# A fused attention and expert stage: a three-deep schedule over half blocks, turned one-hots loaded from memory, and the experts' last layer on fp32 operands

## What was changed

The change does four things. The products of a tile are spread over up to 77 half blocks, so that a step holds the edges of tile s + 2, the norms of tile s + 1 and the experts of tile s; norms and experts have semaphores, buffers and one pair of PSUM banks each. The turned one-hots are made once in the convolution stage (five blocks in one operation per graph), stored, and loaded per graph in the last stage. The experts' last layer takes its input and weight as fp32 in one matmul in place of three on fp16 pairs, so the second layer's output is written once by ScalarE and not split, and the weights Wo are loaded as they are. A product of the experts waits for each of its two banks by itself. The core of the diff:

```diff
@@ the schedule @@
-WHEN = {"attnT": 4, "o": 6, "up_0": 9, "up_1": 10, "down": 13, "rowsT": 16, "route": 18, "l1_0": 18, "l1_1": 19, "mixT": 20,
-        "l2_0": 21, "l1_2": 22, "l2_1": 23, "l3_0": 24, "bo_0": 24}
-for _n, _x in enumerate(CHAIN[6:]):
-    WHEN[_x] = 25 + _n * 14 // 18
+HALVES = 2 * BS
+LAYERS = {x: HALVES + n * 37 // len(CHAIN) for n, x in enumerate(CHAIN)}
+PE_AT = {"attnT": 4, "o": 8, "up_0": 20, "up_1": 23, "down_0": 28, "down_1": 29, "rowsT": 35, "route": 39,
+         "mixT": 44, "bo_0": 45, "bo_1": 46, **LAYERS}
+ACT_AT = {"attnT": 5, "o": 9, "gn_std": 13, "gn_hi": 17, "up_0": 21, "up_1": 24, "ln_std": 32, "rowsT": 36, "mix_exp": 41,
+          "mixT": 45, **{x: n + 1 for x, n in LAYERS.items() if x[:2] != "l3"}}
+DVE_AT = {"attnT": 6, "g_stats": 10, "g_sums": 12, "g_scale": 14, "g_out": 16, "g_low": 18, "x_bias": 21, "x1": 30, "r_stats": 31,
+          "r_out": 33, "rowsT": 37, "logit": 40, "mix": 42, "mixT": 46, "bo_0": 47, "bo_1": 48,
+          **{x: n + 1 for x, n in LAYERS.items() if x[:2] == "l3"}}
+POOL_AT = {"up_0": 22, "up_1": 25, **{x: n + 2 for x, n in LAYERS.items() if x[:2] == "l1"}}
...
-            schedule(None, lambda b, h: edges_step(0, b, h), None, late)
-            with eng.Fori(0, NS - 2) as i:
-                schedule(i, lambda b, h: edges_step(i + 1, b, h), product, late)
-            schedule(NS - 2, lambda b, h: edges_step(NS - 1, b, h), product, late)
+            body(0, None, None)
+            body(1, 0, None)
+            with eng.Fori(0, NS - 3) as i:
+                body(i + 2, i + 1, i)
+            body(NS - 1, NS - 2, NS - 3)
             for b in range(2):
                 for half in range(2):
                     edges_step(NS, b, half)
-            schedule(NS - 1, None, product, late)
+            body(None, NS - 1, NS - 2)
+            body(None, None, NS - 1)
@@ PSUM banks @@
-        pair = [t["psum"][:, 4:6, :], t["psum"][:, 6:8, :], t["psum"][:, 0:1, :]]
-        for n, x in enumerate(CHAIN):
-            PAIR[x] = n % 2
+        norm_bank, expert_bank, mix_bank = t["psum"][:, 6:8, :], t["psum"][:, 4:6, :], t["psum"][:, 0, :]
@@ TensorE: one wait per bank @@
+                    def free(bank):
+                        if last is None:
+                            if bank == 0:
+                                st = DV.norms if p in NORMS else DV.experts
+                                e.wait_ge(st.sem, st.before(s))
+                        elif p not in CHAIN:
+                            if bank == 0 and last in TAKEN:
+                                wait(*TAKEN[last])
+                        elif last[:2] == "l3":
+                            wait(DV, f"{last}_add{bank}")
+                        else:
+                            wait(AC, f"{last}_{bank}")
@@ TensorE: the last layer @@
-                        wait(DV, f"l2_{ex}_lo1")
+                        wait(AC, f"l2_{ex}_1")
                         for g in range(TG):
+                            if g % 2 == 0:
+                                free(g // 2)
                             for k in range(KC):
-                                m = parts3(bk[0:GN, g // 2, (g % 2) * D:(g % 2 + 1) * D],
-                                           lambda pa: parts_of(f"l2_{ex}")[:, pa, k, g * GN:(g + 1) * GN],
-                                           lambda pw: we[:, ex, 2, k, pw, :], k == 0, k == KC - 1)
+                                m = e.matmul(bk[0:GN, g // 2, (g % 2) * D:(g % 2 + 1) * D],
+                                             wide_of(f"l2_{ex}")[:, k, g * GN:(g + 1) * GN], w3(ex)[:, k, :],
+                                             start=(k == 0), stop=(k == KC - 1))
@@ ScalarE and VectorE: the second layer's output @@
-                            v.activation(wide_of(p)[:, m], bk[:, m, 0:TT], ACT.Relu, scale=scale, bias=bias)
-                            v.activation(parts_of(p)[:, 0, m], bk[:, m, 0:TT], ACT.Relu, scale=scale, bias=bias).then_inc(AC.sem, 1)
+                            i = v.activation(wide_of(p)[:, m], bk[:, m, 0:TT], ACT.Relu, scale=scale, bias=bias)
+                            if p[:2] != "l2":
+                                i = v.activation(parts_of(p)[:, 0, m], bk[:, m, 0:TT], ACT.Relu, scale=scale, bias=bias)
+                            inc(i)
-                    elif p[:2] == "l2":
-                        for m in range(KC):
-                            wait(AC, f"{p}_{m}")
-                            inc(v.tensor_tensor(parts_of(p)[:, 1, m], wide_of(p)[:, m], parts_of(p)[:, 0, m], ALU.subtract))
@@ convolution stage, VectorE, once per graph @@
+                def turn_hot(graph, g):
+                    v.wait_ge(loc_loaded[g % 2], 8 * (graph - g % 2 + 2))
+                    v.wait_ge(kvo_free, graph + 1)
+                    v.tensor_scalar(turned[g % 2][:], locb[g % 2][:], t["nid"][0:GN, :], None, ALU.is_equal
+                                    ).then_inc(turned_ready, 1)
@@ last stage, loads per graph @@
-                    sp.dma_start(locb[k % 2][:], row(t["lrow"][bass.ds(graph * BPG * WIN, BPG * WIN)], 128)
-                                 ).then_inc(loc_loaded[k % 2], 16)
                     for part in range(2):
+                        sp.dma_start(hotT[k % 2][64 * part:64 * part + BN],
+                                     t["hotT"][bass.ds(graph * GN, GN), :].rearrange("(j p) e -> p j e", p=BN)
+                                     ).then_inc(q_loaded[k % 2], 16)
@@ weight preparation @@
+                    if n < NX:
+                        sp.dma_start(k["w3"](n), a["Wo"][n].rearrange("(k p) o -> p k o", p=128)).then_inc(last_loaded, 16)
```

More of the change, by code:

```diff
@@ L181, in prologue @@
         off = sb("off", [HB, 2], F32)
-        nodei = sb("nodei", [128, 2], I32)
+        nodei = sb("nodei", [128, 3], I32)
+        nodef = sb("nodef", [128, 2], F32)
         ioti = sb("ioti", [128, GBIN], I32)
@@ L685, in conv_fast @@
         qo = [sb(f"qo{k}", [GN, 2, D], F16) for k in range(2)]
+        locb = [sb(f"loc_rows{k}", [GN, WIN], F16) for k in range(2)]
+        turned = [sb(f"turned_hot{k}", [GN, WIN], F16) for k in range(2)]
+        loc_loaded = [sem(f"loc_rows_loaded{k}") for k in range(2)]
+        turned_ready = sem("turned_hot_ready")
         q_low, sync_ticks = sem("q_low"), sem("sync_ticks")
@@ L716, in _, with load_loc, store_graph @@
                     sp.dma_start(bias[:, k * D:(k + 1) * D], row(a[f"{n}_bias"], GN)).then_inc(lb, 16)
-                with sp.Fori(0, NG // 2) as i:
-                    for g in range(2):
[L719 to L725, removed]
+                lrow = t["lrow"].rearrange("(w e) -> w e", e=WIN)
+                def load_loc(graph, k):
+                    sp.dma_start(locb[k][:], lrow[bass.ds(graph * BPG, BPG), :].unsqueeze(1).broadcast_to([BPG, BN, WIN])
+                                 ).then_inc(loc_loaded[k], 16)
+                def store_graph(graph, k, more):
+                    sp.wait_ge(kv_ready, graph + 1 + C_RING)
+                    sp.dma_start(t["kv"][bass.ds(graph * GN, GN), :], kvo[k][:]).then_inc(stored, 16)
+                    sp.wait_ge(q_low, graph + 1)
+                    sp.sem_inc(sync_ticks)
+                    sp.dma_start(t["qt"][bass.ds(graph * GN, GN), :, :], qo[k][:]).then_inc(stored, 16)
+                    sp.wait_ge(turned_ready, graph + 1)
+                    sp.sem_inc(sync_ticks)
+                    sp.dma_start(t["hotT"][bass.ds(graph * GN, GN), :], turned[k][:]).then_inc(stored, 16)
+                    if more:
+                        load_loc(graph + 2, k)
+                    sp.wait_ge(stored, 48 * (graph + 1))
+                    sp.sem_inc(kvo_free)
+                for k in range(2):
+                    load_loc(k, k)
+                with sp.Fori(0, NG // 2 - 1) as i:
+                    for g in range(2):
+                        store_graph(2 * i + g, g, True)
+                for graph in range(NG - 2, NG):
+                    store_graph(graph, graph % 2, False)
             @block.gpsimd
@@ new lines @@
+ACT_OF.update({"attnT": ["attnT_hi"], "o": ["o_out"], "rowsT": ["rowsT_hi"], "mixT": ["mixT_hi"]})
+DVE_OF = {x: halves(x, "add") if x[:2] == "l3" else [x] for x in in_order(DVE_AT)}
+DVE_OF.update({"attnT": ["attnT_lo"], "g_stats": ["gn_st"], "g_sums": ["gn_mv", "gn_a", "gn_b", "gn_c", "gn_d"],
+               "g_scale": ["gn_e", "gn_f", "gn_g", "gn_h"], "g_out": ["gn_out"], "g_low": ["gn_lo"],
+               "r_stats": ["ln_st", "ln_mv"], "r_out": ["ln_rstd", "ln_out"], "rowsT": ["rowsT_lo"],
+               "logit": ["logit", "lmax", "lsub"], "mix": ["lsum", "lrec", "mix"], "mixT": ["mixT_lo", "mix_d"],
+               "bo_0": ["bo_0_add1"], "bo_1": ["bo_1_add1"]})
@@ new lines, with __init__, of, at @@
+POOL_OF = {x: halves(x, "lo") for x in in_order(POOL_AT)}
+class Both:
+    def __init__(self, sems, of):
+        self.norms = Steps(sems[0], [x for p in of if p in NORMS for x in of[p]])
```

(150 more changed lines are left out.)

248 lines of the change are left out of this document (122 added, 126 removed).

## The computation

```python
hn = graph_norm(layernorm(x))
Q, K, V = (relu(segment_sum((hn @ W[r])[etype, src], dst) + bias) for q, k, v)
score = exp(clip(sum(K[src] * Q[dst], -1) / sqrt(32), -10, 10))
attn  = segment_sum(score * V[src], dst) / (segment_sum(score, dst) + 1e-6)
h2 = graph_norm(attn @ O_w + O_b)
x  = x + relu(h2 @ ffn1_w + ffn1_b) @ ffn2_w + ffn2_b
y  = layernorm(x)
w  = softmax(mean(y) @ Wr + br)          # per row, 8 experts
h  = relu(bn(y @ W1[e] + b1));  h = relu(bn(h @ W2[e] + b2))
x  = x + sum_e w[e] * (h @ Wo[e] + bo[e])
```

## The kernel as it stood

| what | before |
| --- | --- |
| median of 3 runs | 2986.58 us |
| profiled execution, its own time | 2985.93 us |
| its span | 2982.9 us |
| mean granted clock of TensorE | 0.903 |
| busy: TensorE, VectorE, ScalarE, GpSimd | 2393.2, 1723.5, 1016.1, 1916.6 us |
| DMA | 416.19 MB, mean 140 GB/s |

### One profiled run, no edit

One profiled execution on the slowest core, in us unless ns is written; L12 is line 12 of the kernel. 1 busy time (PEld: TensorE's weight loads), 2 busy tenths in 40 slices (PEclk: granted clock), 3 DMA queues, 4 the chain that ended last, 5 costly groups with the idle time before them and its releaser, 6 DMA issues.

```text
span 2982.9 us, 45866 instructions
## 1 busy us (share of the span) xinstructions
PE 2393.2 (80%) x15374; PEld 1772.5 (59%) x15374; DVE 1723.5 (58%) x3789; ACT 1016.1 (34%) x1975; POOL 1916.6 (64%) x1896
## 2 busy tenths in 40 slices
PE   4627998989998989636797969787888979797967
PEld 2316777777777777524565656565655656565644
DVE  3552333323333333267878787877878787878733
ACT  2441111111111111121453535354545445453625
POOL 3217777777777777357676767675766666676702
PEclk8658999999999999867898989998998989898979
DMA  7543444444444444467555455555564555556400
GB/s 176 168 131 112 121 120 121 120 121 120 120 121 120 121 120 121 126 206 229 155 155 167 135 177 146 166 151 170 148 181 134 165 153 155 162 150 182 115 14 8
DMA packets 173500, 416.19 MB, mean 140 GB/s; under 512 B 32182, under 2 KB 83828, under 8 KB 172904
## 3 DMA queue, kind: packets, MB, share of 16 engines
q0 software_dynamic: 107328, 321.62, 37.4%
q1 hardware_dynamic: 64566, 85.10, 9.0%
q10 hardware_dynamic: 1442, 7.33, 1.0%
HBM read 381.01 MB, written 32.88 MB: 139 GB/s over the span
## 4 chain that ended last, share of the span: by engine, by line
PE 33%; DVE 11%; issue 5%; DMA 3%; ACT 2%; POOL 2%; DVEq 0%; ACTq 0%; POOLq 0%
PE banks L1824 22%; PE banks L1808 9%; DMA kv_rows<-kv_table,kv_stage 3%; POOL kv_rows L1514 2%; DVE kv_rows L1633 2%; PE banks L1796 2%; DVE score_raw L1666 2%; DVE prod L1659 1%; DVE x_tile L1777 1%; DVE wide L1723 1%; ACT parts L1601 1%; DVE st L1695 1%; ACT wide L1600 1%; PE banks L1846 1%; DVE wide L1748 0%
## 5 line engine op out<-in xcount | busy, mean ns | idle before, releaser
L1514 POOL DMA_INDIRECT kv_rows<-kv_table,kv_stage x800 | 859.8, 1075 | 299.5 <-issue 215.2
L738 POOL DMA_INDIRECT rows<-hn_table,src_stage x800 | 757.8, 947 | 276.9 <-issue 239.1
L857 PE MATMUL banks<-w_parts,agg 128*125 128x384 f16 x4320 | 751.7, 332 | 0.0
L857 PEld LDWEIGHTS banks<-w_parts,agg 128*125 128x125 f16 x4320 | 585.8, 139 | 106.9
L1808 PE MATMUL banks<-kv_rows,hot_node 128*125 128x264 f32 x1600 | 451.0, 431 | 151.2 <-DVE kv_rows L1633 110.0
L1808 PEld LDWEIGHTS banks<-kv_rows,hot_node 128*125 128x125 f32 x1600 | 324.0, 210 | 236.5 <-issue 157.8
L795 DVE TENSOR_TENSOR agg<-banks,agg 128x450 f16<-128x450 f32 x200 | 125.3, 627 | 587.1 <-ACT agg L755 587.1
L1533 POOL TENSOR_TENSOR parts<-wide,parts 128x500 f16<-128x500 f32 x200 | 242.9, 1225 | 302.8 <-ACT parts L1601 301.9
L755 ACT ACTIVATE agg<-banks 128x450 f16<-128x450 f32 x200 | 111.7, 558 | 719.1 <-PE banks L843 715.2
L1600 ACT ACTIVATE wide<-banks,bn_bias,bn_scale 128x500 f32<-128x500 f32 x320 | 244.9, 765 | 228.8 <-PE banks L1824 224.4
L843 PE MATMUL banks<-hot,rows 128*128 128x108 f16 (+2 forms) x3200 | 215.8, 223 | 129.7 <-DMA rows<-hn_table,src_stage 129.4
(11 more groups left out here) (214 smaller groups left out, 2197.5 us busy)
## 6 DMA issues: line engine op xcount, KB each, us to landing
loc_rows<-node_in_window SPq DMA_DIRECT2D x40, 640.0 KB, 5.8
rows<-hn_table,src_stage POOLq DMA_INDIRECT x800, 3.7
kv_rows<-kv_table,kv_stage POOLq DMA_INDIRECT x800, 3.9
kv_table<-kvo SPq DMA_DIRECT2D x40, 250.0 KB
relation_weights<-res SPq DMA_DIRECT2D x12, 576.0 KB
weights_back<-relation_weights SPq DMA_DIRECT2D x9, 768.0 KB, 9.8
x_in<-in_x POOLq DMA_DIRECT2D x10, 500.0 KB, 14.9
hn_table<-hl SPq DMA_DIRECT2D x10, 500.0 KB
```

The source lines that it names most:

```text
L738: p.indirect_dma_start(out=rows[b % RING][:, k, :], out_offset=None, in_=t["tab"], in_offset=bass.IndirectOffsetOnAxis(ap=stage[q][:, col: ...
L857: m = e.matmul(cps[g % 2][h][0:GN, 0:HC], agg[g % 2][:, pa, kc, r, :], w[:, r, kc, pw, h * HC:(h + 1) * HC], start=(first == 0), stop=(fir ...
L1514: p.indirect_dma_start(out=kv[b % RK][:, k, :], out_offset=None, in_=t["kv"], in_offset=bass.IndirectOffsetOnAxis(ap=stage[h][:, col:col + ...
```

## Forecast, written ahead of the run

TensorE's and GpSimd's work was taken to bound full steps; 118 + 122 + 8 x 143 + 105 + 102 + 10 gave 1601 us after 1289.7 us against 1693, 92 less, thus 2895 us, range 2845 to 2950.

## Measured

The edit cost 2.1% of the run time.

The changed kernel takes 3047.62 us (median of 4 runs, 3046.15 to 3049.22) against 2986.29 us before (4 runs, 2979.46 to 2987.98). The ratio is 1.0213, with a 95% interval of 1.0199 to 1.0226: it is slower by 61 us. The profiled execution has a span of 3045.9 us, 63.0 us over the one of before.

The account below looks back on a forecast made before the run.

Parts of the forecast that it names:

- the length of a full step: Last stage, eight steps holding edges, norms and experts together: estimated at 143 us each, against 160.6 us before.
- 130 us at full clock: TensorE's work in a full step, some 130 us, including 6.6 us more for the experts' fp32 last layer.
- GpSimd (135 us): GpSimd's floor for a full step: 80 gathers at 1.38 us plus 24.4 us, 135 us.
- one pair of banks and some unevenness: Allowance in a full step for the experts' single bank pair and uneven work, reaching the 143 us estimate.
- 24 and 12: Full step: about 24 us removed or moved on VectorE and 12 us on ScalarE, neither ending the step by itself.
- 118 + 122 + 105 + 102 + 10 = 457 us: Last stage outside eight full steps: edges alone 118, next step 122, norms with experts 105, final experts 102, edges' end and store 10.
- some 4 us of waits per expert: Tail, last tile's experts on one bank pair: some 4 us of eviction waits beside about 8.5 us of products each.
- The dearer fp32 layer: Experts' last layer on TensorE: eight fp32 products need about 3.45 us against 2.62 us, 6.6 us more a step.
- The strongest way to the other side: Single expert banks and engine lockstep keep steps near 159 us; with the longer tail about 3020 us; slower given 0.07.

## Afterwards

### Why the prediction was wrong

The prediction gave 2895 us, faster by 3%; the kernel took 3047.6 us, slower by 2.1%.

**The main cause of the measured outcome is an order in SyncE's queue.** In the kernel before, SyncE issued the loads of a step's four graphs and only then waited for a tile's last expert product to store the tile. The changed kernel waits for that product between these loads: the q window and the turned one-hots for the next step's first graph are issued only behind the store, at the moment when TensorE needs them. TensorE waited 12.2 to 13.9 us for them in seven steps, 91.3 us in all, and ran at a granted clock of 0.50 for 6.5 to 9.4 us behind each. With these loads alone put before the wait, the kernel took 2949.2 us: 98 us less, and 1.2% faster than the kernel before (interval 1.0% to 1.4%). The change would have been a gain without it.

**The step that failed is the length of a full step, estimated at 143 us.** The prediction built it from the work of TensorE (130 us at full clock) and GpSimd (135 us), one pair of banks and some unevenness. Measured over eight turns, from 1540.3 to 2827.4 us, it was 160.9 us, and 8 x 17.9 = 143 us is nearly the whole miss of 153 us. The larger part of it is a wait that the prediction put at nothing: it looked only at work and banks, and never laid the transfers' issue order against the places of the products, though the change itself moves the wait for the store in between the loads. With the order mended the same eight turns took 149.0 us each, so 12 of the 18 us go with the order.

About 6 us of each 18 stay, and that part is a size that was set too low. A turn without the wait for the load, 150.3 us long, holds 135.8 us of TensorE's work at a granted clock of 0.98, where 130 was estimated, and 14.5 us of idle time. Its largest waits are the weighing of the v rows (3.6 us in two waits) and the router weights' way to the product of the experts' bias (2.6 and 2.7 us). GpSimd did not hold it: it still waited 16.2 us for TensorE's add-ups there. What was taken off VectorE and ScalarE was 17.3 and 10.1 us of busy time a step, not 24 and 12.

**The rest was forecast within 12 us.** Outside the eight turns the prediction had 118 + 122 + 105 + 102 + 10 = 457 us, and from 1289.7 us on 469 us were measured: 129.2 us to the first transposition of the attention rows, which stands some 10 us into a step, 121.4 us for the turn with norms but no experts (forecast 122), and 218.5 us from the last transposition to the end, against 132.7 before. The deeper schedule leaves the experts of two tiles behind the edges instead of one. Of the 86 us more in this tail, 29 us went with a second pair of PSUM banks for the last tile alone: the kernel then took 3018.9 us instead of 3047.6, and an expert 8.5 us instead of 12.7. The other 57 us go with 62 us more of TensorE's work, the experts of one more tile; the first turn, from which experts are now absent, gave back 40 of them. The forecast of some 4 us of waits per expert was right (3.6 us of waits in the timeline, 4.2 us less with the second pair).

**The dearer fp32 layer was sized right, but in the kernel before it hardly showed.** The prediction added 6.6 us of it to TensorE's work of a step. Eight fp32 products start over 3.45 us (2975.33 to 2978.78 us in the run with two pairs of banks) and the 24 of fp16 pairs over 2.62 us (1972.93 to 1975.55 us before), a ratio of 1.32. But put into the kernel before by itself, the layer cost 9.2 us in all and not the 66 us that ten tiles of 6.6 us would make: the turn stayed at 160.4 us, while TensorE's busy time rose by 49 us: it had 26 us of idle time in a step there. In the changed kernel, where a turn without the wait for the load leaves 14.5 us of idle time, no run has the layer in fp16 pairs, so its price there is open.

**The strongest way to the other side had the right size for the wrong reason.** It named 159 us a step and 3020 us in all, and blamed the single expert banks and the engines' lockstep. The steps did stay at 161 us, but with those banks left as they were they fell to about 149 us as soon as the loads were moved. The longer tail in it was right; that its step came near the measured one is luck.

**Two parts of the change were not run by themselves.** The three-deep schedule and the loading of the turned one-hots are only measured together, so how much of the gain of a step is due to each is open. The size of the loads is not what held TensorE: the wait went with the same loads issued earlier.

### What to carry to other kernels

When a schedule is stretched, lay the queue that issues the transfers beside it like an engine of its own: here one wait of SyncE held back the loads behind it for 69 us (1923.5 to 1992.7 us), and a store that waits for the end of a step must not stand before loads that the next step's start needs. Price the fill and drain of a deeper pipeline apart from its steps: here the added level left one more tile's experts behind the last edges, 57 us, and took 40 us out of the first turn; the difference, and what single banks add in the drain, the steps have to earn. A row that names a DMA as what ended a wait asks for the time of issue first, and only then for the transfer's length.

### What the runs showed of the hardware that was not expected

Behind the wait of 12.6 us TensorE ran at a granted clock of 0.50 until 2019.4 us: a look-up took 1.03 instead of 0.60 us, an add-up 3.86 instead of 1.94 us. From 2019.5 us on the granted clock was 1.00, and at 2021.3 us a look-up took 0.60 us. Behind the seven waits the stretch at 0.50 lasted 6.5 to 9.4 us more. In six of them it began inside the long wait, 2.9 to 4.2 us after the wait's start, and in the last it was there 2.6 us before the wait. A shorter stretch came without the long wait too. The add-up ahead of it, behind a wait of only 2.15 us, took 3.39 us, at a granted clock of 0.50 from 1995.6 to 1998.9 us. With the loads issued earlier a stretch at 0.50 remained there, from 1963.7 to 1967.2 us (2.93 us for that add-up, 1.06 us for the next look-up, 2.02 us for the next add-up). The granted clock of a turn rose from 0.93 to 0.98, and TensorE's busy time fell from 139.2 to 135.8 us. That did not make the wait cost more than itself: its other idle time grew from 10.9 to 14.5 us, and the turn became 12.4 us shorter.

The same sign, a gap that comes back every turn, had two different causes in this one kernel. In the tail it was a missing second pair of banks, which made an expert 4.2 us shorter; the gap of 12.6 us in the loop went by an order of issue with the same buffers.
